# An attention block with mixture of experts on one core: value products in plain fp32, tokens and results in two buffers

## The chip, the core and the metric

The kernel runs on one core of a Trainium2 chip. The core has TensorE (PE in the views; its weight loads stand on a line of their own, PEld), VectorE (DVE), ScalarE (ACT), GpSimd (POOL) and SyncE (SP, which issues the DMAs). Each takes its own instructions in their written order, and they hand work over through semaphores. The metric is the device time of one execution in microseconds. Lower is better.

## What is computed

64 images become 36 patch embeddings each, with a class token ahead and 32 text tokens behind: 69 tokens of 256 numbers. Then comes causal attention with 16 heads of 16 numbers and a bias by distance, then a layer of eight experts of which each token uses two.

```python
attn = jnp.einsum('bhqd,bhkd->bhqk', Q, K) / jnp.sqrt(jnp.float32(HD))
attn = jnp.where(causal[None, None], attn + bias[None], -jnp.inf)
attn = jax.nn.softmax(attn, axis=-1)
out = jnp.einsum('bhqk,bhkd->bhqd', attn, V)
...
h = h + _L0_attn_ref(_layernorm(h, axis=-1), L0_attn_W_Q, L0_attn_W_K, L0_attn_W_V, L0_attn_W_O)
h = h + _L0_ffn_ref(_layernorm(h, axis=-1), L0_ffn_w_gate, L0_ffn_w_in, L0_ffn_w_out)
```

## The kernel before

There are three stages. The first embeds the patches and folds the experts' two weight matrices into one each (the products of L444, in plain fp32), up to about 133 us. The second is the attention, to about 533 us. The third runs output projection, gate and experts over the tokens. The change lies in the second.

Most products work in a short form of fp32 called fp32r. To keep the precision, a value is split into a high and a low half, and `mm3` sums three products: high by high, low by high, high by low (L417 to L419).

Attention goes over 16 groups of four samples. A loop over group g has four steps t, one per sample s = 4g + t, and each engine's order is written out in its own `group`. In step t TensorE computes the scores of the next sample (`scores`; the first product is L513), turns the output of the sample two back (`turn_out`, L546), does half of the projections of the next group (`item`), turns the probabilities of this sample so that keys lie on partitions (`turn_probs`, L523), weighs the values of the sample before (`weigh`, L537 and L539) and does the other half of the projections. In steps 0 and 1 the items are keys and queries (0 to 3), in steps 2 and 3 values (4 and 5).

The first 64 queries of a sample go this way. The last five, the tail, go for four samples at once through one PSUM bank `X`: `tail_scores` at the end of step 0, a softmax over the other engines, `tail_turn` in step 2, and `tail_weigh` in two halves in step 3.

Around it: VectorE finds row maxima and shifts (`row_maxima`), ScalarE takes exponentials, `pt_hi` is ScalarE's copy of the turned probabilities and `pt_lo` VectorE's remainder (L1226). A weighing gives, per block of heads, results with the high and with the low half of the values; ScalarE copies the low ones to `o_low`, VectorE adds them (L1234), and divides by the sum (`o_nat`, L1240). `vnat` holds the values as high and low halves; SyncE spreads them by DMA into `vbd` (`spread_v`), as it spreads queries into `qbd` (`spread_q`) once their low halves (L1202) are there. GpSimd spreads keys into `kbd` (L1000). `split_tokens` splits the normalised tokens of the group after the next into `xg_hi` (ScalarE) and `xg_lo` (GpSimd, L1019); there is one buffer for it, and the projections read it until the end of step 3. All copies on ScalarE have line L721.

The results of one weighing fill two PSUM banks, so `weigh` waits until the last sample's output was divided, turned and copied out (`on_ready`, `ot_done`).

## Time and profile before

| | us |
|---|---|
| three runs, median (lowest to highest) | 817.02 (810.56 to 819.08) |
| the profiled execution: its own time | 817.71 |
| its span, first to last instruction | 815.9 |
| TensorE matmuls busy | 752.2 (92%) |
| VectorE busy | 584.9 (72%) |
| GpSimd busy | 400.3 (49%) |
| ScalarE busy | 367.5 (45%) |
| mean granted TensorE clock | .946 of 2.4 GHz |

A busy share is an average over stages with different limits, and matmuls are recorded longer than the time from one to the next, since they are pipelined. So stretches and starts are read below: when an instruction started, what it waited for (in brackets: the idle time before it and what released it), and the clock that was granted.

### The profile page before, as it was taken

What the parts mean: (1) busy time and instruction counts of PE and PEld (TensorE: products, weight loads), DVE (VectorE), ACT (ScalarE), POOL (GpSimd) and SP (SyncE); (2) the same over time, 40 slices, a digit from 0 to 9 for tenths busy, and PEclk for the clock granted to TensorE, in tenths of its full rate; (3) what the DMA queues carried; (4) which work ended last, traced back from release to release, by engine and by line L of the source; (5) the groups of instructions that cost most, each with busy time, mean ns of one, the idle gap of its engine ahead of it and who ended that gap; (6) DMA issues with size and microseconds to landing.
All of it is one profiled execution on the core that took longest, in us unless ns stands there. A gap on an engine that the chain in (4) does not pass through costs nothing.

```text
span 815.9 us, 16671 instructions
## 1 busy us (share of the span) xinstructions
PE 752.2 (92%) x4879; PEld 647.6 (79%) x4879; DVE 584.9 (72%) x1640; ACT 367.5 (45%) x906; POOL 400.3 (49%) x432
## 2 busy tenths in 40 slices
PE   5899998999999999999999999869999999999997
PEld 4778887889888989888898998747677677677774
DVE  1474554787777787776778758558888888888884
ACT  4333334353444444444444434225455455465553
POOL 0351315553354455345445524015757766766776
PEclk9999999999998999998999969659999999999999
DMA  9856530322222221222221122000000000000000
GB/s 326 320 198 228 198 112 10 73 39 38 51 51 45 45 42 34 40 51 45 48 48 39 35 44 53 1 1 13 14 19 18 14 20 21 13 20 19 13 19 24
DMA packets 84440, 49.86 MB, mean 61 GB/s; under 512 B 71865, under 2 KB 78646, under 8 KB 83382
## 3 DMA queue, kind: packets, MB, share of 16 engines
q1 hardware_dynamic: 84406, 49.43, 22.5%
q8 instruction: 18, 0.29, 0.1%
q14 instruction: 16, 0.13, 0.1%
HBM read 28.11 MB, written 4.52 MB: 40 GB/s over the span
## 4 chain that ended last, share of the span: by engine, by line
PE 46%; DVE 24%; issue 15%; POOL 6%; ACT 4%; SPq 2%; DMA 1%; DVEq 1%; POOLq 0%; ACTq 0%
PE psum L417 11%; PE psum L419 9%; PE psum L418 9%; PE psum L444 5%; PE psum L523 3%; POOL kbd L1000 3%; PE psum L537 2%; POOL xg_lo L1019 2%; DVE gtmp L1363 2%; DVE o_nat L1240 2%; DVE gtmp L1361 1%; PE psum L539 1%; DMA win_s<-in_w_in 1%; DVE rowmax L1218 1%; DVE normed L1220 1%
## 5 line engine op out<-in xcount | busy, mean ns | idle before, releaser
L1000 POOL TENSOR_TENSOR kbd<-kt,masks 128x1024 fp32r<-128x1024 f32 x64 | 120.7, 1896 | 8.8 <-PE psum L419 5.9
L417 PE MATMUL psum<-me_hi,x_h 128*128 128x512 f32 (+1 forms) x280 | 119.5, 427 | 0.1
L925 ACT ACTIVATE scaled<-psum,gtmp 128x256 f32<-128x256 f32 (+1 forms) x210 | 88.0, 470 | 63.4 <-DVE gtmp L1367 38.9
L418 PE MATMUL psum<-me_hi,x_l 128*128 128x512 f32 (+1 forms) x280 | 110.9, 396 | 0.0
L419 PE MATMUL psum<-me_lo,x_h 128*128 128x512 f32 (+1 forms) x280 | 110.9, 396 | 0.0
L1226 DVE TENSOR_TENSOR pt_lo<-psum,pt_hi 128x512 fp32r<-128x512 f32 x64 | 43.9, 686 | 51.6 <-ACT pt_hi L721 51.5
L721 ACT ACTIVATE feat<-psum 128x128 f32 (+3 forms) x83 | 35.6, 455 | 100.0 <-PE psum L546 94.2
L1019 POOL TENSOR_TENSOR xg_lo<-feat,xg_hi 128x552 fp32r<-128x552 f32 x16 | 21.8, 1362 | 115.9 <-ACT xg_hi L721 115.8
L537 PE MATMUL psum<-vbd,pt_hi 128*128 128x160 f32 x256 | 74.7, 358 | 0.5 <-ACT feat L721 0.5
L1057 POOL TENSOR_TENSOR of_l<-feat,of_h 128x256 fp32r<-128x256 f32 (+1 forms) x35 | 29.8, 853 | 86.3 <-ACT of_h L721 86.3
L721 ACT ACTIVATE pt_hi<-psum 128x512 fp32r<-128x512 f32 x64 | 38.1, 596 | 70.6 <-PE psum L523 70.4
L971 POOL TENSOR_TENSOR xl<-xs,xh 128x768 fp32r<-128x768 f32 x16 | 28.8, 1823 | 80.3 <-ACT xh L721 80.3
L539 PE MATMUL psum<-vbd,pt_lo 128*128 128x80 f32 x256 | 64.7, 261 | 0.0
L419 PEld LDWEIGHTS psum<-me_lo,x_h 128*128 128x128 f32 (+1 forms) x280 | 52.7, 188 | 12.6
L417 PEld LDWEIGHTS psum<-me_hi,x_h 128*128 128x128 f32 (+1 forms) x280 | 52.7, 188 | 10.5 <-ACT logits L721 0.5
L444 PE MATMUL psum<-wout_s,win_s 128*128 128x256 f32 x256 | 58.1, 380 | 2.3 <-DMA win_s<-in_w_in 2.3
L418 PEld LDWEIGHTS psum<-me_hi,x_l 128*128 128x128 f32 (+1 forms) x280 | 53.0, 189 | 7.4
L537 PEld LDWEIGHTS psum<-vbd,pt_hi 128*128 128x128 f32 x256 | 57.4, 224 | 1.2 <-issue 1.2
L539 PEld LDWEIGHTS psum<-vbd,pt_lo 128*128 128x128 f32 x256 | 57.1, 223 | 0.0
L1077 POOL TENSOR_TENSOR part<-scaled 128x256 f32<-128x256 f32 (+1 forms) x70 | 51.5, 736 | 6.5 <-ACT scaled L925 3.4
L1080 POOL TENSOR_TENSOR part<-part 128x256 f32<-128x256 f32 (+1 forms) x70 | 51.4, 734 | 5.5
L444 PEld LDWEIGHTS psum<-wout_s,win_s 128*128 128x128 f32 x256 | 47.4, 190 | 8.4 <-DMA win_s<-in_w_in 2.5
(146 smaller groups left out, 2339.8 us busy)
## 6 DMA issues: line engine op xcount, KB each, us to landing
win_s<-in_w_in SPq DMA_DIRECT2D x16, 512.0 KB, 7.0
wout_s<-in_w_out SPq DMA_DIRECT2D x8, 1024.0 KB, 7.1
qbd<-qt SPq DMA_DIRECT2D x128, 64.0 KB, 2.2
vbd<-vnat SPq DMA_DIRECT2D x128, 64.0 KB, 2.2
xs<-in_x_t SPq DMA_DIRECT2D x9, 768.0 KB, 4.6
out<-hid SPq DMA_DIRECT2D x69, 64.0 KB, 1.9
hid<-in_base SPq DMA_DIRECT2D x1, 1792.0 KB, 14.2
wp<-in_w_patch SPq DMA_DIRECT2D x1, 768.0 KB, 5.1
```

Source lines behind the costliest of these rows:

```text
L417: mm(dst, l_hi, r_hi, start=start, stop=False)
L418: mm(dst, l_lo, r_hi, start=False, stop=False)
L419: return mm(dst, l_hi, r_lo, start=False, stop=stop)
L444: last = mm(me_bank(r), win_s[:, r % 2, j, :], wout_s[:, e % 2, j, :], start=j == 0, stop=j == JC - 1)
L537: mm(dst.rearrange("p (x v) -> p x v", v=HD), pt_hi[:, t % 2, cols], v.rearrange("p e l v -> p (e l) v"), start=True, stop=False)
L539: last = mm(dst.rearrange("p (e l v) -> p e l v", e=VE, l=2)[:, :, 0], pt_lo[:, t % 2, cols], v[:, :, 0], start=False, stop=True)
L721: return nc.scalar.activation(dst, src, ACT.Copy, scale=scale)
L925: nc.scalar.activation(scaled[0:rows, e - DVE_E, :], psum[0:rows, e2, (e % 2) * D:(e % 2 + 1) * D], ACT.Copy, scale=gtmp[0:rows, 6 + j, e: ...
L1000: nc.gpsimd.tensor_tensor(out=kbd[:, t % 2].rearrange("p a (h k) -> p a h k", h=HG), in0=k, in1=mask, op=ALU.mult).then_inc(kbd_ready, 1)
L1077: nc.gpsimd.tensor_tensor(out=q[0:rows], in0=scaled[0:rows, 2 * n, :], in1=scaled[0:rows, 2 * n + 1, :], op=ALU.add).then_inc(part_ready, 1)
L1080: nc.gpsimd.tensor_tensor(out=p[0:rows], in0=p[0:rows], in1=q[0:rows], op=ALU.add).then_inc(part_ready, 1)
L1226: tt(out=pt_lo[:, t % 2, :], in0=psum[:, PT_BANK, :], in1=pt_hi[:, t % 2, :], op=ALU.subtract).then_inc(pt_lo_done, 1)
```

## The change

Probabilities and values are no longer split into halves for the weighing. `pt` and `vnat` are plain fp32, and one plain product takes the place of two fp32r products per block in `weigh` and of three in `tail_weigh`. The copies and remainders that made the halves (`pt_lo`, the low half of `vnat`, `ptl_lo`), the copy `o_low` and the sum behind it are left out. `weigh`, `normalise` and `turn_out` use two buffers by the sample's parity, one PSUM bank each, and `weigh` waits for results of one sample earlier. `xg_hi` and `xg_lo` have two buffers by the group's parity; ScalarE's `split_tokens` stands in step 2 instead of step 3 and waits for projections of one group earlier. The copy of the tail's probabilities stands at step 2 instead of the start of step 3.

```diff
-        vbd = msb("vbd", [P, GS, VE, 2, BLK * HD], F32R)
+        vbd = msb("vbd", [P, GS, VE, BLK * HD])
...
-        xg_hi, xg_lo = msb("xg_hi", [P, DC, GT], F32R), msb("xg_lo", [P, DC, GT], F32R)
+        xg_hi, xg_lo = msb("xg_hi", [P, 2, DC, GT], F32R), msb("xg_lo", [P, 2, DC, GT], F32R)
...
-        vnat = msb("vnat", [S, 2, GS, G2, 2, P], F32R)
+        vnat = msb("vnat", [S, 2, GS, G2, P])
         probs = normed[:].rearrange("p (b x) d -> p b (x d)", b=2)
-        pt_hi, pt_lo = msb("pt_hi", [P, 2, BLK * P], F32R), msb("pt_lo", [P, 2, BLK * P], F32R)
+        pt = msb("pt", [P, 2, BLK * P])
...
-        rden = msb("rden", [P, BLK * 2])
-        o_low = msb("o_low", [P, BLK * 2 * G2 * HD])
-        o_nat = msb("o_nat", [P, P])
+        rden = msb("rden", [P, 2, BLK * 2])
+        o_nat = msb("o_nat", [P, 2, P])
...
-        ptl_hi, ptl_lo = msb("ptl_hi", [S, GS, TR], F32R), msb("ptl_lo", [S, GS, TR], F32R)
+        ptl = msb("ptl", [S, GS, TR])
...
-        OB = psum[:, O_BANK:O_BANK + 2, :].rearrange("p a (b y) -> p (a b) y", b=BLK // 2)
-        OT = OB[:, 0:2, VE * 2 * HD:VE * 2 * HD + MQ]
+
+        def turned_out(t):
+            return psum[:, O_BANK + t % 2, BLK * VE * HD:BLK * VE * HD + P]
...
             def weigh(g, t, s):
 
-                pe.wait_ge(pt_lo_done, s + 1)
+                pe.wait_ge(pt_done, s + 1)
                 pe.wait_ge(vbd_in[t], g * 32 + 32)
-                after(pe, on_ready, s)
-                after(pe, ot_done, s)
+                after(pe, on_ready, s - 1)
+                after(pe, ot_done, s - 1)
                 for b in range(BLK):
-                    dst = OB[:, b, 0:VE * 2 * HD]
-                    cols = slice(b * P, (b + 1) * P)
-                    v = vbd[:, t, :, :, b * HD:(b + 1) * HD]
-                    mm(dst.rearrange("p (x v) -> p x v", v=HD), pt_hi[:, t % 2, cols], v.rearrange("p e l v -> p (e l) v"),
-                       start=True, stop=False)
-                    last = mm(dst.rearrange("p (e l v) -> p e l v", e=VE, l=2)[:, :, 0], pt_lo[:, t % 2, cols],
-                              v[:, :, 0], start=False, stop=True)
+                    dst = psum[:, O_BANK + t % 2, b * VE * HD:(b + 1) * VE * HD].rearrange("p (e v) -> p e v", e=VE)
+                    last = mm(dst, pt[:, t % 2, b * P:(b + 1) * P], vbd[:, t, :, b * HD:(b + 1) * HD], start=True, stop=True)
                 last.then_inc(pv_ready, 1)
...
+                    pe.wait_ge(ptl_done, g + 1)
+                    pe.wait_ge(v_done, g * 2 + 2)
                 w = TR // G2
                 for j in range(GS):
                     dst = X[:, (half * GS + j) * w:(half * GS + j + 1) * w].rearrange("p (c y) -> p c y", c=DC)
-                    p_of = [t_[:, j, :].rearrange("p (c g y) -> p g c y", c=DC, g=G2)[:, half] for t_ in
-                            (ptl_hi, ptl_lo)]
-                    last = mm3(dst, vnat[:, par, j, half, 0, :], vnat[:, par, j, half, 1, :], p_of[0], p_of[1],
-                               True, True)
+                    last = mm(dst, vnat[:, par, j, half, :],
+                              ptl[:, j, :].rearrange("p (c g y) -> p g c y", c=DC, g=G2)[:, half], start=True, stop=True)
...
-            def split_tokens(g):
-                after(act, proj_ready, g * ITEMS)
-                copy(xg_hi[:], group_columns(g)).then_inc(xs_hi, 1)
+                    copy(vnat[:, par, 2 * u:2 * u + 2], bank[0:S, :].rearrange("p (s g x) -> p s g x", s=2, g=G2)
+                         ).then_inc(v_done, 1)
+
+            def split_tokens(g, par):
+                after(act, proj_ready, (g - 1) * ITEMS)
+                copy(xg_hi[:, par], group_columns(g)).then_inc(xs_hi, 1)
...
-            def probs_hi(t, s):
+            def probs_out(t, s):
                 act.wait_ge(pt_ready, s + 1)
                 after(act, pv_ready, s - 1)
-                copy(pt_hi[:, t % 2, :], psum[:, PT_BANK, :]).then_inc(pt_hi_done, 1)
-
-            def out_low(s):
-                act.wait_ge(pv_ready, s + 1)
-                after(act, osum_ready, s)
-                copy(o_low[:].rearrange("p (b e v) -> p b e v", b=BLK, v=HD), o_bank(slice(0, P))[:, :, 0:VE - 1, 1]
-                     ).then_inc(olow_ready, 1)
...
-            def tail_hi(g):
+            def tail_probs_out(g):
                 act.wait_ge(tt_ready, g + 1)
                 after(act, tpv_ready, g)
-                copy(ptl_hi[:], X[0:S, 0:GS * TR].rearrange("p (s r) -> p s r", s=GS)).then_inc(thi_done, 1)
+                copy(ptl[:], X[0:S, 0:GS * TR].rearrange("p (s r) -> p s r", s=GS)).then_inc(ptl_done, 1)
...
             def group(g, par, e, last_group=False):
                 for t in range(GS):
                     s = g * GS + t
-                    if t == 3:
-                        tail_hi(g)
                     if not (isinstance(g, int) and g == 0 and t < 2):
-                        out_turned(s - 2)
+                        out_turned(t, s - 2)
                     if t == 1:
                         tail_exp(g)
                     if t < 2 and not last_group:
                         item(g + 1, 1 - par, 2 * t)
-                    probs_hi(t, s)
+                    probs_out(t, s)
                     if not (last_group and t == GS - 1):
                         exponentials((t + 1) % GS, s + 1)
-                    if not (isinstance(g, int) and g == 0 and t == 0):
-                        out_low(s - 1)
+                    if t == 2:
+                        tail_probs_out(g)
                     if not last_group:
                         item(g + 1, 1 - par, 2 * t + 1 if t < 2 else t + 2)
-                    if t == 3 and not (last_group or isinstance(g, int) and g == GROUPS - 2):
-                        split_tokens(g + 2)
+                    if t == 2 and not (last_group or isinstance(g, int) and g == GROUPS - 2):
+                        split_tokens(g + 2, par)
...
-                nc.gpsimd.tensor_tensor(out=xg_lo[:], in0=group_columns(g), in1=xg_hi[:], op=ALU.subtract
+                nc.gpsimd.tensor_tensor(out=xg_lo[:, par], in0=group_columns(g), in1=xg_hi[:, par], op=ALU.subtract
...
-            def probs_lo(t, s):
-                dve.wait_ge(pt_hi_done, s + 1)
-                tt(out=pt_lo[:, t % 2, :], in0=psum[:, PT_BANK, :], in1=pt_hi[:, t % 2, :], op=ALU.subtract).then_inc(pt_lo_done, 1)
-
-            def normalise(s):
-
-                dve.wait_ge(olow_ready, s + 1)
-                after(dve, ot_ready, s)
-                nc.vector.reciprocal(rden[:].rearrange("p (b h) -> p b h", b=BLK), o_bank(slice(0, P))[:, :, VE - 1, 0, 0:2])
-                hi_of = o_bank(slice(0, P))[:, :, 0:VE - 1, 0]
-                tt(out=hi_of, in0=hi_of, in1=o_low[:].rearrange("p (b e v) -> p b e v", b=BLK, v=HD), op=ALU.add
-                   ).then_inc(osum_ready, 1)
-                dve.wait_ge(osum_ready, s + 1)
+            def normalise(t, s):
+
+                dve.wait_ge(pv_ready, s + 1)
+                after(dve, ot_ready, s - 1)
+                rd = rden[:, t % 2, :]
+                nc.vector.reciprocal(rd.rearrange("p (b h) -> p b h", b=BLK), o_bank(t, slice(0, P))[:, :, VE - 1, 0:2]
+                                     ).then_inc(rden_ready, 1)
+                dve.wait_ge(rden_ready, s + 1)
...
                         tail_sums(g)
                     if t < 2 and not last_group:
                         item(g + 1, 1 - par, 2 * t)
-                    probs_lo(t, s)
                     if not (opening and t == 0):
-                        normalise(s - 1)
-                    if not last_group:
-                        item(g + 1, 1 - par, 2 * t + 1 if t < 2 else t + 2)
+                        normalise((t - 1) % GS, s - 1)
+                    if t < 2 and not last_group:
+                        item(g + 1, 1 - par, 2 * t + 1)
                     if t == 0:
```

ScalarE, steps 2 and 3 of the fourteenth group, before (L721 is every copy; the tile `normed` holds the probabilities, `feat` takes the turned outputs):

```order
L721 ACTIVATE feat<-psum 128x2x64
L721 ACTIVATE pt_hi<-psum 128x512
L829 ACTIVATE normed<-normed 128x512
L721 ACTIVATE o_low<-psum 128x256
L721 ACTIVATE vnat<-psum 69x4x128
L721 ACTIVATE ptl_hi<-psum 69x320
L721 ACTIVATE feat<-psum 128x2x64
L721 ACTIVATE pt_hi<-psum 128x512
L829 ACTIVATE normed<-normed 128x512
L721 ACTIVATE o_low<-psum 128x256
L721 ACTIVATE vnat<-psum 69x4x128
L721 ACTIVATE xg_hi<-feat 128x552
```

and after (L712 is every copy):

```order
L712 ACTIVATE feat<-psum 128x2x64
L712 ACTIVATE pt<-psum 128x512
L820 ACTIVATE normed<-normed 128x512
L712 ACTIVATE ptl<-psum 69x320
L712 ACTIVATE vnat<-psum 69x512
L712 ACTIVATE xg_hi<-feat 128x552
L712 ACTIVATE feat<-psum 128x2x64
L712 ACTIVATE pt<-psum 128x512
L820 ACTIVATE normed<-normed 128x512
L712 ACTIVATE vnat<-psum 69x512
```

The copy of the tail's probabilities now stands ahead of step 2's value copy, the token split between the two steps, and `o_low` is gone from both.

VectorE, step 1 of a group in the looped part, before:

```order
L1218 TENSOR_REDUCE rowmax<-psum 128x8
L1220 TENSOR_TENSOR normed<-psum,rowmax 128x512
L1256 TENSOR_REDUCE tsum<-ext 80x4
L1258 RECIPROCAL tden<-tsum 80x4
L1202 SCALAR_TENSOR_TENSOR qt<-psum,qt 128x276
L1226 TENSOR_TENSOR pt_lo<-psum,pt_hi 128x512
L1232 RECIPROCAL rden<-psum 128x8
L1234 TENSOR_TENSOR psum<-psum,o_low 128x4x4x16
L1240 TENSOR_TENSOR o_nat<-psum,rden 64x128 x2
L1202 SCALAR_TENSOR_TENSOR qt<-psum,qt 128x276
```

and after:

```order
L1194 TENSOR_REDUCE rowmax<-psum 128x8
L1196 TENSOR_TENSOR normed<-psum,rowmax 128x512
L1227 TENSOR_REDUCE tsum<-ext 80x4
L1229 RECIPROCAL tden<-tsum 80x4
L1184 SCALAR_TENSOR_TENSOR qt<-psum,qt 128x276
L60 REGISTER_ALU
L1205 RECIPROCAL rden<-psum 128x8
L1211 TENSOR_TENSOR o_nat<-psum,rden 64x128 x2
L1184 SCALAR_TENSOR_TENSOR qt<-psum,qt 128x276
```

Between the row maxima and the second query remainder (the second `qt` row) stand neither the probabilities' remainder nor the sum any more.

## Rows read from the trace of the kernel before

**Rows 1.** Busy time by stretch: length, PE, PEld, DVE, ACT, POOL, clock, DMA.
```profile
167.00:480.00 313.00, 294.08 (x2353) 276.36 (x2351) 236.54 (x547) 137.41 (x325) 145.80 (x131) 0.93 0.23 44
505.00:533.00 28.00, 21.75 (x135) 19.73 (x133) 16.87 (x42) 8.51 (x21) 2.55 (x2) 0.71 0.06 10
```
**Rows 2.** Timeline of GpSimd (start, duration): token splits at the ends of four loops.
```profile
166.94 1.37 POOL L1019 TENSOR_TENSOR xg_lo<-feat,xg_hi 128x552 fp32r<-128x552 f32 x1 [8.29 <-ACT xg_hi L721]
...
334.83 1.36 POOL L1019 TENSOR_TENSOR xg_lo<-feat,xg_hi 128x552 fp32r<-128x552 f32 x1 [8.39 <-ACT xg_hi L721]
...
357.42 1.36 POOL L1019 TENSOR_TENSOR xg_lo<-feat,xg_hi 128x552 fp32r<-128x552 f32 x1 [6.77 <-ACT xg_hi L721]
...
479.23 1.35 POOL L1019 TENSOR_TENSOR xg_lo<-feat,xg_hi 128x552 fp32r<-128x552 f32 x1 [9.30 <-ACT xg_hi L721]
```
**Rows 3.** Timeline of TensorE in the loop from 405.5 us on.
```profile
406.47 0.27 PE L546 MATMUL psum<-ident,o_nat 128*128 128x128 f32 x1
407.30 0.39 PE L417 MATMUL psum<-xg_hi,wqkv_hi 128*128 128x276 f32 x1 [0.56 <-POOL xg_lo L1019]
...
412.33 0.40 PE L513 MATMUL psum<-bias 76*128 76x512 bf16 x1
...
413.28 0.27 PE L546 MATMUL psum<-ident,o_nat 128*128 128x128 f32 x1
413.31 0.37 PE L417 MATMUL psum<-xg_hi,wqkv_hi 128*128 128x276 f32 x1
...
416.25 0.39 PE L513 MATMUL psum<-bias 76*128 76x512 bf16 x1
...
417.51 0.33 PE L546 MATMUL psum<-ident,o_nat 128*128 128x128 f32 x1 [0.15 <-DVE o_nat L1240]
...
420.86 0.39 PE L513 MATMUL psum<-bias 76*128 76x512 bf16 x1
...
421.79 0.27 PE L546 MATMUL psum<-ident,o_nat 128*128 128x128 f32 x1
422.77 0.29 PE L417 MATMUL psum<-ptl_hi,vnat 69*128 69x40 f32 x1 [0.71 <-DVE ptl_lo L1262]
...
424.13 0.32 PE L417 MATMUL psum<-wqkv_hi,xg_hi 128*69 128x256 f32 x1
```
**Rows 4.** VectorE by line (busy us, mean ns), and timelines of VectorE and SyncE.
```profile
L1226 DVE TENSOR_TENSOR pt_lo<-psum,pt_hi 128x512 fp32r<-128x512 f32 x64 | 43.9, 686 | 51.6 <-ACT pt_hi L721 51.5
...
L1234 DVE TENSOR_TENSOR psum<-psum,o_low 128x256 f32<-128x256 f32 x64 | 26.0, 407 | 0.0
...
417.49 0.45 DVE L1202 SCALAR_TENSOR_TENSOR qt<-psum,qt 128x276 fp32r<-128x276 f32 x1
...
418.04 5.29 SPq L362 DMA_DIRECT2D qbd<-qt  x8
```
**Rows 5.** Timeline of TensorE, weight loads by line: fp32r blocks, and plain fp32.
```profile
408.52 0.32 PE L537 MATMUL psum<-vbd,pt_hi 128*128 128x160 f32 x1
...
408.75 0.32 PE L537 MATMUL psum<-vbd,pt_hi 128*128 128x160 f32 x1
...
124.96 3.62 PE L444 MATMUL psum<-wout_s,win_s 128*128 128x256 f32 x16
...
L444 PEld LDWEIGHTS psum<-wout_s,win_s 128*128 128x128 f32 x256 | 47.4, 190 | 8.4 <-DMA win_s<-in_w_in 2.5
```
**Rows 6.** Busy time and clock by stretch: one whole loop, then two pieces of another.
```profile
334.80:357.40 22.60, 21.14 (x183) 19.77 (x182) 17.95 (x43) 10.44 (x25) 11.16 (x10) 1.00 0.24 46
421.50:424.20 2.70, 1.99 (x18) 1.77 (x18) 2.47 (x5) 0.68 (x3) 0.12 (x1) 1.00 0.48 98
424.20:427.70 3.50, 3.50 (x20) 3.50 (x19) 0.69 (x1) 1.12 (x2) 0.00 (x0) 0.53 0.48 86
```
**Rows 7.** Chain that ended last (start, us): the end of the last loop.
```profile
526.81 0.32 PE psum L546
...
527.57 0.47 PE psum L537
```

105 lines of the change are left out of this document (43 added, 62 removed).

## The prediction

> **What bounds the kernel now.** I read the busy time by stretch first [rows 1]: the attention loop is almost half of the span, TensorE is busy 294 of 313 us in its steady part and no other engine is above 237. Busy matmul time is not the bound by itself, so next came the length of one loop over a group of four samples. The splits of the tokens into `xg_lo` mark it [rows 2]: from the second loop to the fifteenth 479.23 - 166.94 = 312.29 us for 13 loops, 24.02 each; one that ran at the full TensorE clock [rows 6] took 357.42 - 334.83 = 22.59. The third view is TensorE's timeline in one loop at full clock [rows 3]; the reader is to see three places where it stands still. An output transpose (L546) and the projection behind it are .03 us apart where nothing is late (413.28 to 413.31), but .83 at step 0 (406.47 to 407.30), released by `xg_lo`: .80 us lost. From a step's scores (L513) to its output transpose it is .95 at step 1 (412.33 to 413.28) and 1.26 at step 2 (416.25 to 417.51), released by `o_nat`: .31 lost. At step 3 .98 pass before the tail's products (421.79 to 422.77), released by `ptl_lo`: .95 lost. So TensorE bounds the loop, with three waits a loop on VectorE, ScalarE and GpSimd. The fourth view is the granted clock [rows 6]: right after the third wait and the 12 tail products the clock is .53 for 3.5 us, the lower level of 1.2 GHz for nearly all of it. The mean loop pays 24.02 - 22.59 = 1.43 us for such stretches.
>
> **The change, part by part.** *Weighing, `weigh`.* Before, each of four blocks has two fp32r products, with 160 and 80 columns; one block starts .23 after the last (408.52 to 408.75) [rows 5], .11 per weight load. No plain fp32 product stands in this loop, but those that fold the experts' weights at the start (L444) are plain: 8 products in each of 16 records are 128, and their loads number 256, so one plain product is two passes [rows 5]. Sixteen such passes with 256 columns took 3.62 us, .226 each, so 80 columns stream in at most 80/256 x .226 = .071. A pass then costs between .071 (the stream sets it) and .182 (.071 plus a load of .11, nothing overlapped). I take .11. The tail products below cost .113 with 40 columns, which is a load with next to no stream, and an fp32r block with 240 columns costs just two such loads: load and stream lie side by side here. Eight passes before, eight after: about .9 us either way, nothing saved on TensorE.
>
> On this step the Trainium skill speaks against the change. "FP8 and Floating Point Precision", section TensorE Precision Notes, says that true FP32 takes four passes; if each loaded its own weights, the weighing would take 16 x .11 = 1.78, but the trace shows two loads per product [rows 5]. "TensorE: Matmul & The Clock Gate", Part 3, says that a load overlaps with running matmuls only where the row groups differ, which here would be .182 per pass; the fp32r blocks at .23 for two loads show otherwise, for plain passes of so few columns no row does.
>
> *Tail products, `tail_weigh`.* 12 passes from 422.77 to 424.13 are .113 each at 40 columns, so the load sets them too [rows 3]. Three passes per product become two: 24 become 16 per loop, saving 8 x .113 = .90 us. If nothing overlapped, a pass would be .036 (40/256 x .226) + .11 = .146 and the saving 24 x .113 - 16 x .146 = .37, so a loss is excluded; if only the stream counted, it would be up to 24 x .113 - 16 x .036 = 2.1.
>
> *Two token buffers.* The split moves from behind step 3's value copy to behind step 2's, and no longer waits for the projections that still read the old buffer. The wait of .80 goes. The copy on ScalarE and the 1.36 us on GpSimd [rows 2] now lie beside steps 2 and 3. Behind the copy stands step 3's output copy, which may now be one sample late before TensorE waits for it; GpSimd idled 6.8 to 9.3 us for this split [rows 2] and has 146 of 313 us to do [rows 1], so both are covered. Were the cover gone, the old .80 would be back.
>
> *VectorE.* `pt_lo` (686 ns) and the sum with the low half (407 ns) go, four times a loop [rows 4]; value and tail halves too. 4 x (.686 + .407) = 4.4 of 18.2 us per loop (236.5/13). The reciprocal now hands over to the scaling by a semaphore, in the place of the old one behind the sum. Without `pt_lo` and the sum the output of step 0's sample is ready about 1 us sooner, and the .31 at step 2 goes.
>
> *Tail probabilities a step sooner, in one copy.* ScalarE does it right behind the transposes of step 2 instead of behind the value copy, and `ptl_lo` does not follow. TensorE has a value product and the scores (.93, 420.86 to 421.79 [rows 3]) before it needs them, and the copy is one 320-column tile: the .95 goes. Behind this copy stand the value copy and the split; the value copy is needed only by DMAs for the next group.
>
> *Two result buffers.* `weigh` waits for the output of two samples back rather than the last. It counts in the last loop, where a step has no projections between them: .76 for the very last sample (526.81 to 527.57) [rows 7].
>
> *What is late next.* The second query item's low half ended at 417.49 + .45 = 417.94, SP issued the first of 8 query DMAs at 418.04, and the scores that need it began at 420.86, 2.82 later [rows 3, 4]. After, counted from the start of step 1: TensorE's item ends with the step at 3.92 (412.33 to 416.25), with the drain of its last matmul about 4.1 (an estimate); ScalarE's copy, taken as long as VectorE's half, and the half (.45 each), which no longer stands behind `pt_lo` and the sum, put the first DMA at about 5.1 and the scores at 7.9. TensorE gets there after steps 1 and 2: 420.86 - 412.33 = 8.53, less .31 and a DMA wait of about .2 now at its end, 8.0. That is a tie: no wait, and nothing to spare.
>
> **The sum.** A steady loop at full clock: 22.59 - .80 - .31 - .95 - .90 = 19.6 us. With no long wait ahead of the tail products, and those a third shorter, I take the full clock for all of it: 24.02 - 19.6 = 4.4 us, times 13, 57 us. The first loop ends at 166.94 [rows 2] and has no earlier results to weigh and turn at its start; I count 3 for it. The fifteenth, from 479.23 on, I count as a mean one: 4.4. The last (28 us, clock .71 [rows 1]) has no projections to cover anything: three steps lose the sum (.41 [rows 4]), the copy of the low half, taken as long, and a hand-over of .1, 2.7 in all; 8 tail passes at the halved clock 1.8; half of the .76, since the copy that `weigh` waited for was short: together 5. That is 57 + 3 + 4.4 + 5, or 70 us. Patch embedding and the expert stage are untouched. The profiled execution took 817.7 us (span 815.9 and 1.8 around it), .7 above the median shown: 817.7 - 70 = 748 us.
>
> **The rivals.**
> *The clock doesn't come back.* 16 tail passes of 40 columns stay in each loop. For it: the fall at 424.2 came after the wait and these products together [rows 6], and no row parts the two. Against: a loop with all three waits in it kept the full clock (22.59 [rows 2, 6]). Price: 1.43 x 15 = 21 us, 769 us.
> *A new wait takes the place.* The tie at the query DMA, or GpSimd's key spreading behind the split, turns into .5 to 1.2 us per loop: 8 to 18 us, 756 to 766 us. Against it: VectorE and GpSimd get 4 us more air per loop.
> *Passes set by the stream.* At .071 the weighing saves 8 x .04 = .32 per sample, 20 us over 64, of which the DMA tie gives back half; the tail products win some .5 per loop. 724 to 735 us. Against it: fp32r blocks and tail passes alike cost one load time per pass [rows 3, 5].
> *Loads not overlapped.* 8 x .182 - .89 = .57 per sample, 36 us, and 16 x (.146 - .113) x 16 loops, 8 us: 792 us. This is the mechanism of the second rule named above; [rows 5] bear it out for no fp32r block.
> *Slower.* Each plain product takes four passes with four loads. Weighing costs .89 more per sample, 57 us, and the tail products 32 passes for 24, +.9 instead of -.9, 29 us: 748 + 86 = 834 us. It decides from 1.1 us more per sample on (70/64). The 256 loads for 128 products speak against it [rows 5]. This is the mechanism of the first rule named above.
> That the change does nothing would need the waits to have been covered; they stand in TensorE's own idle time.
>
> **How the numbers follow.** Full clock and no new wait, 740 to 757 us: .57. Clock not back: .17. New wait: .12. Stream-bound passes: .06. Loads not overlapped: .04. Four passes, or half clock through the loop: .04. The likeliest gives 748 us. From 733 to 773 the first three cases are held with a part of the fourth, about .88 of the chance. A measurement of this kernel can tell about 1% from no change; all cases but the last lie more than 1% below: faster .95, same .02, slower .03.
>
> **What would show it.** In the profile after: splits of `xg_lo` 19.4 to 19.9 us apart; no idle of TensorE released by `xg_lo`, `o_nat` or the tail's probabilities in the steady loops; 512 passes of 80 columns on the weighing line, .11 apart; a granted clock near 1.0 from 145 to 450 us; TensorE busy all but the whole loop. Wrong it would be if the scores of step 3 wait for the query DMA by over .5 us, if the clock stays near .93, or if one weighing takes clearly more than .9 us.

## The result and the profile after

The changed kernel took 743.35 us, the median of four runs (737.72 to 748.02); the kernel before, on the same chip, 818.05 (810.56 to 822.21). The ratio is .9093, with a 95% interval from .8985 to .9201: 9% faster. The profiled execution of the changed kernel took 747.94 us, with a span of 746.1.

The first view is the busy time of each engine by stretch, with the granted clock (PEclk), for the changed kernel. The columns are those of [rows 1], the marks the starts of the `xg_lo` splits 3 and 16, as in [rows 2].

```profile
161.93:414.87 252.94, 252.30 (x2260) 244.99 (x2259) 165.06 (x404) 122.10 (x274) 145.44 (x131) 1.00 0.22 41
```

Thirteen loops took 252.94 us for 312.29: 19.46 each for 24.02. TensorE is busy all of it but .6 us, at the full clock; VectorE went from 236.5 to 165.1 us. The waits of the same thirteen loops on TensorE (us in total, times, longest) are one line long:

```profile
PE psum L511 <- DMA qbd<-qt: 0.6, 1, 0.6
```

The third view is TensorE's timeline in one loop, the lines that answer to [rows 3] (start, duration):

```profile
303.83 0.27 PE L539 MATMUL psum<-ident,o_nat 128*128 128x128 f32 x1
303.86 0.37 PE L415 MATMUL psum<-xg_hi,wqkv_hi 128*128 128x276 f32 x1
...
305.14 1.02 PE L533 MATMUL psum<-vbd,pt 128*128 128x80 f32 x8
305.95 0.37 PE L415 MATMUL psum<-xg_hi,wqkv_hi 128*128 128x276 f32 x1
...
308.87 0.40 PE L511 MATMUL psum<-bias 76*128 76x512 bf16 x1
...
309.45 0.28 PE L415 MATMUL psum<-kbd,qbd 128*128 128x256 f32 x1
309.57 0.28 PE L416 MATMUL psum<-kbd,qbd 128*128 128x256 f32 x1
...
309.81 0.27 PE L539 MATMUL psum<-ident,o_nat 128*128 128x128 f32 x1
...
312.78 0.39 PE L511 MATMUL psum<-bias 76*128 76x512 bf16 x1
313.72 0.27 PE L539 MATMUL psum<-ident,o_nat 128*128 128x128 f32 x1
...
316.83 0.39 PE L511 MATMUL psum<-bias 76*128 76x512 bf16 x1
317.76 0.27 PE L539 MATMUL psum<-ident,o_nat 128*128 128x128 f32 x1
317.87 0.98 PE L569 MATMUL psum<-ptl,vnat 69*128 69x40 f32 x8
318.68 0.31 PE L415 MATMUL psum<-wqkv_hi,xg_hi 128*69 128x256 f32 x1
```

At step 0 the projection (303.86) follows the output transpose by .03 us, where .83 stood before. The output transposes follow the scores by .94 at steps 1 and 2, where 1.26 stood at step 2. At step 3 the tail's products follow the transpose by .11 (317.76 to 317.87), so they no longer wait for the probabilities. A weighing is 8 passes in .81 us (305.14 to 305.95), and half of the tail's products 8 passes in .81 (317.87 to 318.68). All three waits are gone, and nothing but the one wait of .6 has taken their place.

To see where the rest went, stretches are needed that begin at the same work in both kernels. The `xg_lo` split doesn't serve for that, since it now stands a step sooner. The scores at the start of a loop do (L513, now L511). The stretches are the first loop, the next thirteen, the fifteenth, and the last one up to the end of the attention, before the change,

```profile
144.15:166.78 22.63, 21.54 (x172) 20.22 (x173) 16.75 (x37) 10.50 (x23) 10.03 (x10) 0.92 0.36 68
166.78:480.19 313.41, 294.49 (x2355) 276.75 (x2355) 236.76 (x547) 137.49 (x326) 146.05 (x131) 0.93 0.23 44
480.19:504.55 24.36, 23.41 (x182) 22.28 (x183) 17.71 (x41) 10.21 (x24) 12.06 (x11) 0.88 0.23 44
504.55:532.50 27.95, 22.20 (x138) 20.16 (x137) 17.26 (x42) 8.17 (x20) 2.55 (x2) 0.71 0.06 10
```

and after:

```profile
147.40:166.81 19.41, 18.55 (x164) 17.66 (x165) 11.88 (x27) 9.74 (x20) 12.95 (x11) 1.00 0.31 56
166.81:418.87 252.06, 251.42 (x2252) 244.11 (x2251) 164.78 (x403) 121.92 (x273) 145.44 (x130) 1.00 0.22 41
418.87:438.17 19.30, 19.30 (x175) 18.76 (x175) 12.67 (x31) 9.12 (x20) 9.81 (x9) 1.00 0.22 41
438.17:457.50 19.33, 16.31 (x130) 15.16 (x129) 11.69 (x31) 6.47 (x15) 2.54 (x2) 0.91 0.07 11
```

They give 3.2, 61.4, 5.1 and 8.6 us, 78.3 in all. The first mark stands 3.3 us later than before (147.40 for 144.15), and from 457.5 on the rest takes 288.6 us for 283.4, 5.2 more, though no instruction of it changed. 78.3 - 3.3 - 5.2 = 69.8, and 817.7 - 69.8 = 747.9.

The 3.3 us at the front come from the clock of this execution: it was .66 from 30 to 35 us and .57 from 133 to 137, where the kernel before had 1.00 in both stretches. In the profiled executions of a_tok1, a_dup80, a_tail24, a_dve and a_t32 (below) the clock stayed full there, and their first loop starts at 143.2 to 144.5.

### The profile page after: what moved, and what is told of

Same layout as the page of the kernel before. It is cut to its first block, busy times and chain, and to the rows that moved or that the text cites. A ratio compares the mean times of both kernels' runs of the same rounds, so it can differ in the third digit from the quotient of the medians.

```text
span 746.1 us, 16098 instructions
## 1 busy us (share of the span) xinstructions
PE 697.8 (94%) x4751; PEld 605.9 (81%) x4751; DVE 498.4 (67%) x1464; ACT 348.9 (47%) x842; POOL 399.3 (54%) x432
## 4 chain that ended last, share of the span: by engine, by line
PE 71%; DVE 14%; issue 7%; SPq 3%; DMA 2%; ACT 1%; POOL 1%; DVEq 0%; POOLq 0%; ACTq 0%
PE psum L415 15%; PE psum L417 14%; PE psum L416 14%; PE psum L533 7%; PE psum L442 6%; PE psum L521 4%; PE psum L569 3%; PE psum L511 2%; DVE gtmp L1326 2%; DVE gtmp L1324 2%; DMA win_s<-in_w_in 1%; DVE rstd L1119 1%; SPq L329 1%; PE psum L427 1%; DVE normed L1124 1%
## 5 line engine op out<-in xcount | busy, mean ns | idle before, releaser
L1194 DVE TENSOR_REDUCE rowmax<-psum 128x8 f32<-128x512 f32 x64 | 44.2, 691 | 50.0 <-PE psum L417 47.5
L712 ACT ACTIVATE feat<-psum 128x128 f32 (+3 forms) x83 | 35.4, 453 | 87.5 <-PE psum L539 81.3
L533 PE MATMUL psum<-vbd,pt 128*128 128x80 f32 x512 | 66.0, 272 | 0.0
L442 PE MATMUL psum<-wout_s,win_s 128*128 128x256 f32 x256 | 61.4, 396 | 2.4 <-DMA win_s<-in_w_in 2.4
L533 PEld LDWEIGHTS psum<-vbd,pt 128*128 128x128 f32 x512 | 63.1, 194 | 0.0
L1006 POOL TENSOR_TENSOR ext<-ext,tden 80x280 f32<-80x280 f32 x16 | 10.4, 650 | 96.4 <-DVE tden L1229 96.4
L442 PEld LDWEIGHTS psum<-wout_s,win_s 128*128 128x128 f32 x256 | 49.7, 199 | 9.4 <-DMA win_s<-in_w_in 2.6
L712 ACT ACTIVATE pt<-psum 128x512 f32<-128x512 f32 x64 | 38.1, 596 | 38.5 <-PE psum L521 38.3
L415 PE MATMUL psum<-kbd,qbd 128*128 128x256 f32 x128 | 48.1, 376 | 0.0
L1196 DVE TENSOR_TENSOR normed<-psum,rowmax 128x512 f32<-128x512 f32 x64 | 44.3, 691 | 2.2
```

The costliest lines, as they stand in the source:

```text
L415: mm(dst, l_hi, r_hi, start=start, stop=False)
L442: last = mm(me_bank(r), win_s[:, r % 2, j, :], wout_s[:, e % 2, j, :], start=j == 0, stop=j == JC - 1)
L533: last = mm(dst, pt[:, t % 2, b * P:(b + 1) * P], vbd[:, t, :, b * HD:(b + 1) * HD], start=True, stop=True)
L712: return nc.scalar.activation(dst, src, ACT.Copy, scale=scale)
L1194: nc.vector.tensor_reduce(out=mx, in_=sc, op=ALU.max, axis=AX_X, negate=True).then_inc(max_done, 1)
L1196: tt(out=probs[:, t % 2, :].rearrange("p (x k) -> p x k", k=MQ), in0=sc, in1=mx.rearrange("p (x o) -> p x o", o=1).to_broadcast([P, HC, MQ ...
```

## The experiments

All names that begin with a_ are the changed kernel with something altered, those with b_ the kernel before. The loop is the mean of thirteen, from the third `xg_lo` split to the 16th; the last column counts how often in these loops the granted clock fell to the lower level.

| kernel | median us | ratio to before (95%) | loop us | falls of the clock |
|---|---|---|---|---|
| before | 818.05 | 1 | 24.02 | 11 |
| after | 743.35 | .909 (.899 to .920) | 19.46 | 0 |
| a_tok1 | 760.79 | .928 (.918 to .938) | 20.81 | 1 |
| a_tail3 | 747.0 | .913 (.905 to .921) | 20.23 | 0 |
| a_res1 | 738.8 | .907 (.897 to .916) | 19.43 | 0 |
| b_plain | 762.04 | .931 (.921 to .940) | 21.18 | 2 |
| b_tplain | 768.62 | .942 (.933 to .951) | 21.31 | 0 |
| b_tok2 | 812.78 | .994 (.989 to .999) | 23.94 | 12 |
| b_tail2 | 807.88 | .988 (.981 to .996) | 23.30 | 7 |
| a_dup80 | 796.2 | .977 (.968 to .987) | 22.90 | 0 |
| a_dup160 | 808.16 | .987 (.979 to .995) | 23.68 | 0 |
| a_tail24 | 767.59 | .939 (.932 to .947) | 21.47 | 3 |
| a_dve | 812.29 | .994 (.990 to .998) | 24.02 | 12 |
| a_t32 | 727.55 | .890 (.882 to .898) | 18.79 | 0 |

The stretch from the end of the attention to the end of the program is the same code in all of them, and took between 277.6 us (a_dup80) and 288.6 (the changed kernel) in the profiled executions. So a few us in a median say little here, and the loop is read instead.

### One part taken back at a time

**One token buffer (a_tok1).**

```diff
-                after(act, proj_ready, (g - 1) * ITEMS)
-                copy(xg_hi[:, par], group_columns(g)).then_inc(xs_hi, 1)
+                after(act, proj_ready, g * ITEMS)
+                copy(xg_hi[:], group_columns(g)).then_inc(xs_hi, 1)
...
-                    if t == 2 and not (last_group or isinstance(g, int) and g == GROUPS - 2):
+                    if t == 3 and not (last_group or isinstance(g, int) and g == GROUPS - 2):
```

> The changed kernel with one token buffer again, split behind step 3's value copy. Theory (the second buffer took away the wait of .80 us for xg_lo at step 0 and nothing else): xg_lo is late by .80 again in 14 loops, loops of 20.2 us for 19.40, about 11 us more than the changed kernel's 743, near 755; granted clock of the loop stays 1.00. Rival (a wait of that size is enough to bring the half clock back): loops of 21 to 21.6, clock .93 to .96, 765 to 775. Rival (the faster VectorE already hides the split): loops of 19.4, 743.

The loop grew by 1.35 us, not by .80. TensorE's timeline at step 0 shows it (idle before in brackets):

```profile
311.08 0.27 PE L539 MATMUL psum<-ident,o_nat 128*128 128x128 f32 x1
312.38 0.39 PE L415 MATMUL psum<-xg_hi,wqkv_hi 128*128 128x276 f32 x1 [1.03 <-POOL xg_lo L1001]
```

From transpose to projection it is 1.30, less the .03 of an undelayed one 1.27: the wait is half as long again as in the kernel before. The split hangs on step 3's projections. Between these and the scores of step 0 stands the second half of the tail's products, now .81 us long (309.34 to 310.15) where it was 1.26 (404.26 to 405.52), so TensorE reaches step 0 about .45 sooner. One fall of the clock behind such a wait (a loop of 22.25 us, the others 20.6 to 21.3) makes the rest. The faster VectorE hides nothing of it.

**The tail's probabilities at the start of step 3 (a_tail3).**

```diff
+                    if t == 3:
+                        tail_probs_out(g)
                     if not (isinstance(g, int) and g == 0 and t < 2):
                         out_turned(t, s - 2)
...
-                    if t == 2:
-                        tail_probs_out(g)
```

> The changed kernel with the copy of the tail's probabilities at the start of step 3 again, behind step 2's value copy and the split; still one copy. Theory (the order on ScalarE, as well as the low half that went, made the .95 us wait): TensorE has the scores (.93) to cover a value copy, the split's copy and a tail copy, so .2 to 1.0 us a loop come back at step 3, loops of 19.6 to 20.4, 746 to 758. Rival (the low half on VectorE was all of the wait): no idle before the tail's products, loops of 19.4, 743. Rival (clock falls behind the wait): loops of 21, clock .93, 768.

The loop grew by .77 us. The tail's products wait in each loop:

```profile
301.71 0.27 PE L539 MATMUL psum<-ident,o_nat 128*128 128x128 f32 x1
302.61 1.08 PE L569 MATMUL psum<-ptl,vnat 69*128 69x40 f32 x8 [0.63 <-ACT ptl L712]
```

.90 for .11, so .79 lost, with one copy and no low half. The clock stays at its full level all the same. ScalarE now does the value copy and the copy for the split ahead of this one. So the place of the copy matters, given where the split stands.

**One result buffer (a_res1).**

```diff
-                after(pe, on_ready, s - 1)
-                after(pe, ot_done, s - 1)
+                after(pe, on_ready, s)
+                after(pe, ot_done, s)
-                    dst = psum[:, O_BANK + t % 2, b * VE * HD:(b + 1) * VE * HD].rearrange("p (e v) -> p e v", e=VE)
+                    dst = psum[:, O_BANK, b * VE * HD:(b + 1) * VE * HD].rearrange("p (e v) -> p e v", e=VE)
...
-            return psum[:, O_BANK + t % 2, BLK * VE * HD:BLK * VE * HD + P]
+            return psum[:, O_BANK, BLK * VE * HD:BLK * VE * HD + P]
```

> The changed kernel with one result buffer: one PSUM bank, one o_nat, weigh waits for the output of the sample before. Theory (the second buffer counts in the last loop only): steady loops of 19.4 as before, the last stretch up to 2 us longer, 743 to 746. Rival (it counts in each step, since the copy of the turned output now ends last): .2 or more a step, loops of 20.2 or longer, 755 and more.

Loops of 19.43 for 19.46: the second buffer brings nothing in the loop. At the end it does. The last sample's weighing waits for the output of the sample before to be copied out, with one buffer

```profile
451.10 0.33 PE L539 MATMUL psum<-ident,o_nat 128*128 128x128 f32 x1
451.88 1.09 PE L533 MATMUL psum<-vbd,pt 128*128 128x80 f32 x8 [0.46 <-ACT feat L712]
```

and not with two (the changed kernel):

```profile
454.16 0.33 PE L539 MATMUL psum<-ident,o_nat 128*128 128x128 f32 x1
454.38 1.09 PE L533 MATMUL psum<-vbd,pt 128*128 128x80 f32 x8
```

That is .78 for .22, so .56 at the end of the whole attention. The whole stretch from the last tail scores to the last output transpose hides it: it took 14.9 us here and 15.1 in the changed kernel, where the clock fell once in it (.59 from 444 to 448 us); a_tok1, with two buffers and the full clock there, took 14.0.

### Parts alone in the kernel before

**All plain products, nothing else (b_plain):** the edits of the three runs above together.

> The kernel before with the plain fp32 products alone: one token buffer, one result buffer, tail probabilities copied at the start of step 3. Theory (the plain products bring what VectorE and the tail passes gave, and the other parts their own waits): 19.4 + .80 (xg_lo) + .2 to 1.0 (tail probabilities) = 20.4 to 21.2 us a loop at full clock, 760 to 772; so about 3 of the 4.6 us that a loop won. Rival (parts overlap: with VectorE lighter no wait is left): 19.4 and 743. Rival (the half clock comes with the waits): 22 or more, 785.

Loops at full clock are 20.95 us (from 184.89 to 289.65 five took 104.76), within what the theory gave, and two of thirteen are longer by a fall of the clock behind the wait for `xg_lo`. Of the wait for the tail's probabilities only .23 came back (.34 from transpose to product, .11 where nothing is late). Without the split ahead of it the copy is nearly early enough even in step 3.

**The tail's products alone (b_tplain).** The low half of the values is left out of these products.

```diff
-                    p_of = [t_[:, j, :].rearrange("p (c g y) -> p g c y", c=DC, g=G2)[:, half] for t_ in
-                            (ptl_hi, ptl_lo)]
-                    last = mm3(dst, vnat[:, par, j, half, 0, :], vnat[:, par, j, half, 1, :], p_of[0], p_of[1],
-                               True, True)
+                    last = mm(dst, vnat[:, par, j, half, 0, :].bitcast(F32),
+                              ptl[:, j, :].rearrange("p (c g y) -> p g c y", c=DC, g=G2)[:, half], start=True, stop=True)
...
-                    if t == 3:
-                        tail_lo(g)
```

> The kernel before with the tail's products alone in plain fp32: 16 passes for 24, one copy of the tail's probabilities and no low half; the low half of the values is left out of these products (no second copy of the values fits beside the two halves). Weighing, token buffer, result buffer and the place of the copy as before. Theory (the tail's passes and the wait ahead of them let the clock fall, and both get shorter): 24.0 - .9 - .2 - 1.4 = 21.5 us a loop, clock near 1.00, about 781. Rival (VectorE's load from the weighing and the other waits keep the clock down): 22.9 us with the clock at .93, 800. Rival (half of the loops): 22.2, 790.

Loops of 21.31 us, and the full clock in all thirteen, with VectorE as busy as before:

```profile
163.89:440.88 276.99, 261.44 (x2252) 245.19 (x2251) 233.26 (x534) 136.16 (x325) 145.05 (x130) 1.00 0.26 50
```

This is the surprise of the study. The smallest part of the change gives 2.71 of the 4.56 us that a loop won: 1.28 against a loop at full clock (22.59 to 21.31), and the 1.43 that the clock had cost in the mean. Its rivals (a clock of .93, or half of the loops) did not come true. On TensorE:

```profile
307.91 0.27 PE L546 MATMUL psum<-ident,o_nat 128*128 128x128 f32 x1
308.07 1.09 PE L576 MATMUL psum<-ptl,vnat 69*128 69x40 f32 x8
...
313.46 0.27 PE L546 MATMUL psum<-ident,o_nat 128*128 128x128 f32 x1
314.74 0.39 PE L417 MATMUL psum<-xg_hi,wqkv_hi 128*128 128x276 f32 x1 [1.01 <-POOL xg_lo L1017]
```

The tail's products start .05 late, so the .95 goes with the low half alone, the copy still in step 3. But .45 turns up at once in the wait for `xg_lo`, which is 1.25 here, for the reason given with a_tok1. With `b_plain`, plain weighing then adds .36 in loops at full clock (21.31 to 20.95). It takes TensorE .81 for .89 a sample, so .3 a loop, and the wait for `o_nat` goes with VectorE's work; .18 more of the wait for the tail's probabilities works against that.

**Two token buffers alone (b_tok2):** the change's own edits to `split_tokens` and `item`.

> The kernel before with two token buffers alone (split behind step 2's value copy). Theory: the wait for xg_lo goes, .80 to 1.25 us a loop (1.25 is what its return cost in a_tok1), loops of 22.8 to 23.2 for 24.02, the waits at steps 2 and 3 and the half clock behind the tail's products stay (clock .93); 800 to 807 for the kernel before's 816. Rival (the idle at step 0 feeds the half clock too): full clock, loops of 21.8, 787. Rival (the time turns up in the wait at step 3): 816.

Almost nothing: loops of 23.94 us. The waits over eleven of these loops (209.44 to 471.24 us):

```profile
PE psum L417 <- DVE ptl_lo L1262: 9.2, 10, 0.9
```

The wait for `xg_lo` is gone and the one for `ptl_lo` is .9 long where it was .7 [rows 3], so a quarter of the .80 turned up in the next wait. The clock took most of the rest: it falls 12 times, once for over 10 us, and the mean over the thirteen loops is .92 for .93. The one loop without a fall took 22.08 us, against 22.59 and 22.61 before. The second rival has the right time, but the next wait is the smaller part of it.

**The tail's probabilities sooner, in halves (b_tail2).**

```diff
-                    if t == 3:
-                        tail_hi(g)
...
+                    if t == 2:
+                        tail_hi(g)
...
-                    if t == 3:
-                        tail_lo(g)
...
+                    if t == 2:
+                        tail_lo(g)
```

> The kernel before with the tail's probabilities alone a step sooner, in their two halves as before: the copy behind step 2's transposes, the low half behind that step's scaling on VectorE. The 24 fp32r tail products stay. Theory (the wait ahead of the tail's products lets the clock fall): wait of .95 gone and most of the 1.43 a loop with it, loops of 21.7 to 22.2, 785 to 792, clock of the loop near 1.00. Rival (the tail products themselves, or what else stands in the loop, let it fall): loops of 23.1, clock .93, 803. Rival (the low half on VectorE now makes the value copy or the next scores late): no gain, 816.

```profile
188.08:468.52 280.44, 266.89 (x2174) 248.99 (x2172) 218.29 (x505) 127.71 (x300) 133.94 (x120) 0.96 0.24 45
```

In a loop of 24.0 us (257.16 to 281.21) the tail's products start .52 behind the transpose, so the wait shrank from .87 to .41 (an undelayed product starts .11 behind, as the changed kernel shows, not .03), and still the clock falls right behind them. That happened in 6 of the 13 loops, and once behind the wait for `xg_lo`; loops without a fall are 22.4 to 22.6. The rival is nearest, with 23.1 us a loop for the 23.30 measured: a shorter wait alone doesn't bring the clock back.

### The price of a pass

**Each weighing product twice (a_dup80), and the extra ones with 160 columns (a_dup160).**

```diff
                 for b in range(BLK):
+                    dst = psum[:, O_BANK + t % 2, b * VE * HD:(b + 1) * VE * HD].rearrange("p (e v) -> p e v", e=VE)
+                    mm(dst, pt[:, t % 2, b * P:(b + 1) * P], vbd[:, t, :, b * HD:(b + 1) * HD], start=True, stop=True)
+                for b in range(BLK):
```

```diff
                 for b in range(BLK):
+                    dst = psum[:, O_BANK + t % 2, b // 2 * 2 * VE * HD:(b // 2 + 1) * 2 * VE * HD].rearrange("p (e v) -> p e v", e=VE)
+                    mm(dst, pt[:, t % 2, b * P:(b + 1) * P], vbd[:, t, :, b // 2 * 2 * HD:(b // 2 + 1) * 2 * HD], start=True, stop=True)
+                for b in range(BLK):
```

> The changed kernel with each weighing product issued twice, the first result written over: 4 more plain products of 80 columns per sample. Theory (TensorE bounds the loop, a plain product is two passes of .106): 8 x .106 = .85 us a sample, loops of 22.8 for 19.4, 64 samples 54 us, about 797. Rival (four passes for a product): the records count two per product here, so no. Rival (something else bounds the loop by now and TensorE has room): loops below 21, under 770.

> As the run with the products issued twice, but the extra four products of a sample have 160 columns for 80 (the results are written over too). Theory (a pass is set by its stream where that is longer than the load: 160/256 x .226 = .141): 8 x .141 = 1.13 us a sample, loops of 23.9, 72 us, about 815; so 80 columns (.071 of stream) are set by the load of .106. Rival (the load sets both): as with 80 columns, 22.8 and 797. Rival (load and stream add up in part): 8 x .18 or more, loops of 25 and longer, 835.

With 80 columns the loop grew by 3.44 us, .86 a sample, .107 a pass: TensorE bounds the loop, without slack. With 160 columns it grew by 4.22, 1.06 a sample, .132 a pass. The timeline of a_dup160 has both side by side:

```profile
323.79 1.25 PE L533 MATMUL psum<-vbd,pt 128*128 128x160 f32 x8
324.88 1.01 PE L536 MATMUL psum<-vbd,pt 128*128 128x80 f32 x8
325.73 0.44 PE L561 MATMUL psum<-ident,ext 80*69 80x80 f32 x4
```

Eight passes of 160 columns take 1.09 us, .136 each; eight of 80 take .85, .106 each, well above half of the former. The stream that the prediction worked out from L444 [rows 5] gives .141 for 160 columns, but it was read too long: a row ends with its last matmul, whose recorded length is .38. The sixteenth pass of that row starts at 128.20 (in the trace of before),

```profile
128.20 0.38 PE L444 MATMUL psum<-wout_s,win_s 128*128 128x256 f32 x1
```

so from start to start a pass of 256 columns takes (128.20 - 124.96)/15 = .216, and one of 160 columns .135, as measured. So below some 125 columns (.106/.136 x 160, an estimate) a plain pass costs its load of 128 columns, above that its stream, and the two lie beside each other. An fp32r pass of 256 columns takes .12 (309.45 to 309.57 in the third view): with so many columns two plain passes, .43, cost more than three fp32r ones, .36.

### The clock

**24 plain tail passes behind the wait (a_tail24):** a_tail3, and two of the four products of each half issued twice.

```diff
-                for j in range(GS):
+                for j in (0, 1, 0, 1, 2, 3):
```

> The changed kernel with the tail's copy at the start of step 3 (as in a_tail3, 20.2 us a loop) and 8 more plain tail products' passes in each loop, issued twice into the same place: 24 passes of 40 columns behind a wait of .6, as before the change, but plain. Theory (24 narrow passes behind a wait let the clock fall): half clock behind them as in the kernel before, 20.2 + .8 + 1.4 = 22.4 us a loop, 777 to 783. Rival (their number is not what counts; the fp32r form or the idle elsewhere in the loop is): full clock, 20.2 + 8 x .103 = 21.1, 757 to 762.

```profile
242.77:265.52 22.75, 22.10 (x181) 21.32 (x181) 12.70 (x32) 9.24 (x22) 11.17 (x10) 0.92 0.19 35
265.52:286.62 21.10, 20.49 (x181) 19.70 (x181) 12.66 (x32) 9.22 (x22) 11.16 (x10) 1.00 0.20 37
```

Ten loops are like the second row, as the rival had it; in three the clock falls behind wait and products, as in the first. With 16 passes behind the same wait it never fell (a_tail3). So eight more passes behind the same wait brought falls back, but in three loops of thirteen only, and neither theory nor rival fits. The fp32r kernels fell more often with 24 (7, 11 and 12 times); whether by their form, by the fp32r weighing or by the idle time elsewhere in their loops, these runs don't tell.

### VectorE

**Two more operations a step on VectorE (a_dve),** in the place of those that went.

```diff
+            def more_work(t, s):
+                after(dve, spare_done, s * 2)
+                tt(out=spare[:], in0=wqkv_hi[:, 0, 0:512].bitcast(F32), in1=wqkv_lo[:, 0, 0:512].bitcast(F32), op=ALU.subtract).then_inc(spare_done, 1)
+                dve.wait_ge(spare_done, s * 2 + 1)
+                tt(out=spare[:, 0:320], in0=wqkv_hi[:, 1, 0:320].bitcast(F32), in1=wqkv_lo[:, 1, 0:320].bitcast(F32), op=ALU.subtract).then_inc(spare_done, 1)
...
+                    more_work(t, s)
                     if not (opening and t == 0):
                         normalise((t - 1) % GS, s - 1)
```

> The changed kernel with two more operations on VectorE in each step ahead of the scaling, 128 x 512 and 128 x 320 elements into a spare tile, in the place of the split of the probabilities and the sum that went. TensorE's work is unchanged. Theory (VectorE was on the path: the query's second low half comes 1.1 us later, and its DMA has no slack): scores of step 3 wait .8 to 1.1 for the query DMA, o_nat up to .3 late, loops of 20.2 to 20.8 for 19.4, 755 to 763. Rival (VectorE has room, 165 of 253 us busy, so it hides): 19.4, 743.

Loops of 24.02 us: 4.6 us are lost for the .8 to 1.4 expected, and at another place. TensorE waits 2.7 us a loop for `o_nat` and never for the query DMA, and the clock falls again in nearly every loop. The cause is an accident of the experiment. Four of VectorE's rows of the two operations, and GpSimd's rows of the same time:

```profile
334.14 2.07 DVE L1222 TENSOR_TENSOR spare<-wqkv_hi,wqkv_lo 128x320 f32<-128x320 f32 x1
340.12 0.68 DVE L1220 TENSOR_TENSOR spare<-wqkv_hi,wqkv_lo 128x512 f32<-128x512 f32 x1
340.84 0.49 DVE L1222 TENSOR_TENSOR spare<-wqkv_hi,wqkv_lo 128x320 f32<-128x320 f32 x1
345.77 2.88 DVE L1220 TENSOR_TENSOR spare<-wqkv_hi,wqkv_lo 128x512 f32<-128x512 f32 x1
```

```profile
333.51 2.34 POOL L984 TENSOR_TENSOR kbd<-kt,masks 128x1024 fp32r<-128x1024 f32 x1
337.10 1.90 POOL L984 TENSOR_TENSOR kbd<-kt,masks 128x1024 fp32r<-128x1024 f32 x1 [1.24 <-PE psum L419]
345.60 0.65 POOL L1008 TENSOR_TENSOR ext<-ext,tden 80x280 f32<-80x280 f32 x1 [6.60 <-DVE tden L1237]
346.21 1.89 POOL L984 TENSOR_TENSOR kbd<-kt,masks 128x1024 fp32r<-128x1024 f32 x1
```

The 320-column operation takes .49 us at 340.84, where GpSimd is idle, and 2.07 at 334.14, where GpSimd spreads keys until 335.85; the 512-column one .68 and 2.88. The latter meets two GpSimd instructions in turn, one on the tail's probabilities and the key spreading behind it, and ends .55 after them. The two late ones end .4 to .6 behind GpSimd's instruction, as if it had begun when that was done. The operations that the change removed read PSUM and took 686 and 407 ns (means of all, [rows 4]). So this run shows that lateness on VectorE reaches TensorE through `o_nat` and brings the clock down with it. It doesn't price the easing of VectorE by the change; that is left to the step from b_tplain to b_plain, which also has the shorter weighing.

### A step further

**The tail's scores in plain fp32 as well (a_t32).** The passes are narrow there too: 24 of 70 columns.

```diff
-                        last = mm3(X[0:TR, j * SP1:(j + 1) * SP1], qtl[:, 0, j, c * w:(c + 2) * w],
-                                   qtl[:, 1, j, c * w:(c + 2) * w], kt[:, par, 0, c, j, :], kt[:, par, 1, c, j, :],
-                                   False, j == GS - 1 and c == DC - 1)
+                        last = mm(X[0:TR, j * SP1:j * SP1 + S], qtl[:, j, c * w:(c + 2) * w], kpl[:, par, c, j, :],
+                                  start=False, stop=j == GS - 1 and c == DC - 1)
...
+                    copy(kpl[:, par, i], bank[:, 0:GT].rearrange("p (s t) -> p s t", s=GS)).then_inc(k_pl, 1)
...
+                    nc.vector.tensor_scalar_mul(qpl[:, i - DC], bank[:, 0:GT].rearrange("p (s t) -> p s t", s=GS)[:, :, MQ:S],
+                                                HD ** -0.5).then_inc(q_pl, 1)
```

> The changed kernel with the tail's scores in plain fp32 as well: 16 passes of 69 columns for 24 of 70, a plain copy of the keys ahead of the high half on ScalarE (two of .45 a loop), a small one of the last queries on VectorE, half of the spreading on GpSimd. Theory (TensorE bounds the loop, a pass is set by its load of 80 columns, .072): 8 x .072 = .58 less, loops of 18.8, 16 of them 9 us, about 734. Rival (the copies ahead of the key's and query's halves make the DMA or the keys late): 19.4 or more, 743 to 750. Rival (69 columns of plain stream are slower than the load): passes of .09, nothing saved.

727.55 us (726.36 to 731.62), faster than both kernels, with loops of 18.79. The added copies disturb nothing: no wait on TensorE is listed in twelve loops, and the clock is full.

```profile
166.33:391.46 225.13, 225.13 (x1982) 218.58 (x1981) 154.03 (x397) 119.05 (x276) 123.83 (x96) 1.00 0.19 42
```

The tail's scores on TensorE's timeline, and the next sample's scores behind them:

```profile
316.65 1.36 PE L554 MATMUL psum<-kpl,qtl 128*80 128x69 f32 x16
317.85 0.38 PE L515 MATMUL psum<-bias 76*128 76x512 bf16 x1
```

16 passes in 1.20 us, .075 each, where 24 fp32r passes took 1.75 (307.12 to 308.87): .55 less of the .67 that a loop won; the one wait for a query DMA, which this run doesn't have, is .05 of the rest. Thirteen loops that are .67 shorter make 8.7 of the 15.8 us between the two medians; the rest lies outside them.

## Why the prediction held, step by step

**The bound.** That TensorE with three waits a loop bounds the attention was right: all three are gone and it idles .6 in 253 us.

**Weighing.** "Nothing saved on TensorE" was nearly right (.81 for .89 a sample), and the load was the right bound: .101 to .107 a pass for the .11 taken. The rival with stream-bound passes (.071) is out. So are the two mechanisms weighed beside it, four loads to a product and loads that wait for the stream. Four more products cost .86 us a sample (a_dup80), .215 each, which is two loads. The Trainium skill, "FP8 and Floating Point Precision", section TensorE Precision Notes, has four passes for true FP32. The trace agrees in the stream alone: two passes of .216 for 256 columns are 3.6 times an fp32r pass of as many (.12). The Trainium skill, "TensorE: Matmul & The Clock Gate", Part 3, lets a load overlap only where row groups differ; passes of .106 (load) and .136 (stream) rule out the .18 that this would make. The same page's Part 2, LDWEIGHTS, gives a load as its columns over 1.2 in ns, 107 for 128 columns and 67 for 80, and the trace agrees: .106, and .072 to .075 a pass in the tail's scores.

**Tail products.** .90 was forecast. It is 24 x .113 - 16 x .101 = 1.10, since the plain pass is a little cheaper too.

**Waits.** All three went, as said, but their sizes belong to the kernel in which they stand. The buffer of the tokens was priced at .80, the wait of before; in the changed kernel its absence costs 1.27 (a_tok1), in the kernel before its presence brings .1 (b_tok2). The .95 at the tail (.87, since an undelayed product starts .11 behind) was put down to the copy's place and its single form together: the single form alone removes it (b_tplain, .05 left), and the sooner place repays what the moved split would cost (a_tail3, .79). A sum of waits, as it was made, holds when all of them go; it prices no single part.

**Result buffers.** Hidden in the steady loop, as said. At the end half of .76 was expected, .38, and a_res1 shows .56.

**What is late next.** Forecast from the start of step 1: first query DMA at 5.1, landed for the scores at 7.9, TensorE there at 8.0. Measured: 313.96 - 308.87 = 5.09, and scores at 316.83 - 308.87 = 7.96.

```profile
313.96 3.32 SPq L362 DMA_DIRECT2D qbd<-qt  x5
```

The tie is there and doesn't cost anything, but for one wait of .6 in thirteen loops.

**The clock.** Full, as forecast. The cause named (the wait together with the tail's products) holds in part: with 16 plain passes neither a wait of .6 ahead of them (a_tail3) nor one of 1.25 elsewhere in each loop with VectorE as loaded as before (b_tplain) let it fall, while a wait of .41 ahead of 24 fp32r passes did in half of the loops (b_tail2). But one fall in a_tok1 and two in b_plain stand right behind a wait of about 1.25 at step 0, with 16 plain passes in the loop, and of the 11 falls before, two (at 263.96 and 383.43 us) stand behind the wait for `xg_lo`. So more passes and longer waits both go with falls, and no run here says what decides in a given loop.

**The sum.** A loop of 19.6 was forecast, and 19.46 measured. The terms held for the first loop (3, measured 3.2) and nearly for the fifteenth (4.4, measured 5.1). Two were too small. The thirteen loops were counted at 57 and gave 61.4 between their scores, 59.4 between the marks of the prediction: each is .14 shorter than forecast, and the last of them had been no mean one (26.25 us from 453.94 to 480.19, clock .85). The last loop was counted at 5 and gave 8.6, and this is the step that failed: its sum took the clock as it was, .71 [rows 1], and priced waits and passes alone, but the clock rose to .91. That is at most 6.4 us of the 8.6 (an estimate: .29 of 27.95 us before, less .09 of 19.33 after, as if TensorE had been busy throughout). Against these 8.3 us more than was counted stand 8.5 that no step spoke of, the opening 3.3 us later and 5.2 us in the third stage. So it is luck that the profiled execution comes out at 747.9 for a forecast of 748, and the median of 743, 5 us below it, is nearer than the steps behind it.

**What stays open.** Why the third stage, the same instructions in the same order, takes 277 to 289 us. One line of its gate (L1324 in the changed kernel, once per tile) places the 5.2 us. Up to the 23rd of 35 tiles, at 641.02, it keeps the pace of the kernel before to within .1 us once the second tile has passed. The next eleven take 88.7 us for 82.5: two rhythms are seen, about 7.5 us a tile in the kernel before, and 7.15 and 8.87 in turn here, 8.0 in the mean.

```profile
641.02 0.28 DVE L1324 TENSOR_SCALAR gtmp<-iota,gtmp 128x8 f32<-128x8 f32 x1
649.89 0.79 DVE L1324 TENSOR_SCALAR gtmp<-iota,gtmp 128x8 f32<-128x8 f32 x1
657.04 0.29 DVE L1324 TENSOR_SCALAR gtmp<-iota,gtmp 128x8 f32<-128x8 f32 x1
```

What starts the second one wasn't tried. Open as well is what lets the clock fall in one loop and not in the next.
